# Idle TensorE products between the last steps of a recurrence

## The diff under test

A helper `fill` issues full f32 products of the identity (stationary) with a 128-column piece of a query weight (moving) into the attention's value bank, which nothing reads from there on. They wait for nothing and signal nothing. In the closing stage three are put behind each of eight steps that have no other TensorE work up to the next step (slots 166, 675, 689, 701, 817, 994, 995, 1008; 166 is the 4th of the 32 steps, 675 the 18th). In the tail three follow each of the steps with k = 5, 6, 7 (twelve steps in all), and four follow at each of the eight places s = 33 to 40, behind the last step. At s = 33 to 35 these stand behind the next-to-last tile's turning (TURN), behind the first and behind the second half of its last-layer product (LAST0, LAST1); the last tile's TURN is at s = 41.

```diff
@@ TensorE's program
+            steps_at = CLOSING_AT["BEAT"]["STEP"]
+            others_at = [at for name, slots in CLOSING_AT["PE"].items() for at in slots]
+            quiet = [at for at, then in zip(steps_at, steps_at[1:]) if at > CLOSING_AT["PE"]["PROJ"][0] and not [o for o in others_at if at <= o <= then]]
...
                     general(n, at)
+                    if n == TILES and at in quiet:
+                        fill(3)
...
+            def fill(count):
+
+                for _ in range(count):
+                    pe.matmul(value_bank[:, 0:P], ident[:, :], wqT[:, 0, 0:P], start=True, stop=True, skip_group_check=True)
...
+                others = [what for what in ("OUT", "TURN", "LAST0", "LAST1") if tail_tiles(s, what)]
+                if s < TAIL_STEPS:
+                    fill(0 if others or k in range(1, 5) else 3)
+                elif TAIL_STEPS < s < TAIL_STEPS + STEPS + 1:
+                    fill(4)
```

## What the kernel has to compute

```python
x = layernorm(x + attention(x))        # 16 heads, one key and value head
x = layernorm(x + ternary_ffn(x))      # 256 -> 1024 -> 256, gelu
x = layernorm(x + ssm_and_cell(x))
x = layernorm(x + fp6_linear(x))       # quantised 256 -> 256

def ssm_and_cell(x):                   # N = H = 128
    xn = norm(x) * norm_g + norm_b
    states = A_pow * cumsum((xn @ B_w.T + B_b) / max(A_pow, 1e-8))
    ssm_out = states @ C_w.T + C_b
    def step(h, xt):                   # 512 steps, one after the other
        cat = concatenate([xt, h])
        ff1 = tanh(cat @ ff1_w.T + ff1_b)
        ff2 = tanh(cat @ ff2_w.T + ff2_b)
        t = sigmoid((cat @ ta_w.T + ta_b) * 0.1 + (cat @ tb_w.T + tb_b))
        return ff1 * (1 - t) + t * ff2
    return x + scan(step, ssm_out) @ out_w.T + out_b
```

## Baseline

| | before |
|---|---|
| median of 3 runs | 1732.21 us (1724.11 to 1740.37) |
| profiled execution, its span | 1731.95 us, 1730.2 us |
| PE busy | 1595.8 us, 92% |
| DVE, ACT, POOL busy | 1314.6, 1240.9, 1083.1 us |

### One profiled run, no edit

The page is one execution under the profiler, slowest core; times in us unless marked ns, Lnnn a source line. Parts: engine busy times, 40 slices in busy tenths (PEclk is TensorE's granted clock), DMA queues, the critical chain, the costliest instruction groups (busy, mean ns, idle before and its releaser), DMA issues.

```text
span 1730.2 us, 78853 instructions
## 1 busy us (share of the span) xinstructions
PE 1595.8 (92%) x32657; PEld 1129.0 (65%) x32657; DVE 1314.6 (76%) x2549; ACT 1240.9 (72%) x2343; POOL 1083.1 (63%) x3296
## 2 busy tenths in 40 slices
PE   5869989999999999999999999999999999998665
PEld 4635656676777677777667777677777677766542
DVE  5547777788888888888888888888888888884654
ACT  3426777777788777787777787777888777877321
POOL 5001235677777777777777777777777777777532
PEclk8869999999999999999999999999999999999965
DMA  9965444344433444433344433444433344420010
GB/s 235 189 91 68 63 65 59 45 73 76 76 68 63 62 75 76 75 64 61 68 76 76 75 65 58 70 75 76 76 65 62 66 76 76 76 46 22 24 30 19
DMA packets 133676, 123.75 MB, mean 72 GB/s; under 512 B 19157, under 2 KB 130825, under 8 KB 133321
## 3 DMA queue, kind: packets, MB, share of 16 engines
q1 hardware_dynamic: 129120, 118.45, 39.7%
q10 hardware_dynamic: 4200, 0.27, 0.2%
HBM read 33.73 MB, written 17.83 MB: 30 GB/s over the span
## 4 chain that ended last, share of the span: by engine, by line
PE 58%; ACT 24%; issue 5%; DVE 4%; DMA 4%; SPq 3%; POOL 2%; ACTq 0%; DVEq 0%; POOLq 0%
PE value_bank L908 11%; PE gen_bank L726 10%; PE score_banks L886 10%; ACT probs L1265 6%; PE gen_bank L733 6%; PE gate_bank L941 5%; PE max_banks L716 5%; ACT hT L1248 5%; ACT L1265 4%; ACT L1248 4%; PE gen_bank L724 3%; ACT hhi L1253 2%; ACT x L1198 2%; PE gen_bank L960 2%; PE gen_bank L950 1%
## 5 line engine op out<-in xcount | busy, mean ns | idle before, releaser
L1317 DVE TENSOR_REDUCE nmax<-max_banks 128x2 f32<-128x1024 f32 x512 | 620.7, 1212 | 77.7 <-PE max_banks L718 76.0
L1265 ACT ACTIVATE probs<-score_banks 128x1024 f32<-128x1024 f32 x512 | 522.7, 1021 | 135.1 <-PE score_banks L888 112.1
L908 PE MATMUL value_bank<-probs,vaug 128*32 128x128 f32 x8192 | 327.0, 278 | 1.6 <-ACT probs L1265 1.1
L908 PEld LDWEIGHTS value_bank<-probs,vaug 128*32 128x32 f32 x8192 | 212.6, 110 | 96.6 <-issue 74.1
L886 PE MATMUL score_banks<-qaug,kaug 64*128 64x512 f32 x512 | 249.5, 487 | 24.1 <-ACT probs L1265 17.9
L888 PE MATMUL score_banks<-qaug,kaug 64*128 64x512 f32 x512 | 249.5, 487 | 0.0
L716 PE MATMUL max_banks<-kaug,qaug 62*128 62x512 f32 x512 | 227.3, 444 | 18.6 <-DVE nmax L1317 6.6
L718 PE MATMUL max_banks<-kaug,qaug 62*128 62x512 f32 x512 | 227.4, 444 | 2.7 <-issue 2.7
L1836 POOL TENSOR_TENSOR diff<-gates 128x16 f32<-128x16 f32 x448 | 100.1, 224 | 199.3 <-ACT gates L1271 198.8
L941 PEld LDWEIGHTS gate_bank<-hseq,ghT 128*32 128x32 f32 x10944 | 141.1, 112 | 63.3 <-POOL hseq L1841 35.6
L941 PE MATMUL gate_bank<-hseq,ghT 128*32 128x16 f32 x10944 | 171.2, 185 | 3.8 <-DVE hseq L1452 1.8
(11 more groups left out here) (228 smaller groups left out, 3591.7 us busy)
## 6 DMA issues: line engine op xcount, KB each, us to landing
qstage<-qhalf SPq DMA_DIRECT2D x384, 128.0 KB
qstage<-qhalf SPq DMA_DIRECT2D x128, 112.0 KB
xt<-in_L_attn_x SPq DMA_DIRECT2D x64, 128.0 KB
xk<-in_L_attn_x SPq DMA_DIRECT2D x16, 512.0 KB, 8.2
residual<-x2s SPq DMA_DIRECT2D x64, 128.0 KB
x2f<-residual SPq DMA_DIRECT2D x64, 128.0 KB
out<-x SPq DMA_DIRECT2D x64, 128.0 KB
qaug<-nmT SPq DMA_DIRECT2D x256, 8.0 KB, 1.9
```

What stands on the lines that cost most here:

```text
L908: last = pe.matmul(value_bank[32 * g:32 * g + 32, :].rearrange("p (k t) -> p k t", k=HG)[:, :, u * BLOCK_POS:(u + 1) * BLOCK_POS], vaug[:, ...
L1265: act.activation(probs[:, beat % 2, :, :], score_banks[:, :, :], ACT.Exp).then_inc(exp_done, 1)
L1317: dve.tensor_reduce(nmax[:, m % 2, at:at + 9:8], max_banks[:, :, :], AX_X, ALU.max, negate=True).then_inc(max_taken, 1)
```

## On the chip

Change in run time: -0.32%.

| | before | with the change |
|---|---|---|
| median of 22 runs | 1731.84 us (1724.11 to 1741.39) | 1728.37 us (1715.62 to 1738.03) |
| ratio to before | | 0.9968, interval 0.9954 to 0.9982 |

The kernel is 0.32% faster by the ratio, 1731.84 x 0.0032 = 5.5 us (3.1 to 8.0 by the interval); the two medians as they stand differ by 3.5 us. The two profiled executions differ by only 1.2 us of span, 1730.2 and 1729.0. They can't be compared as wholes: the last copy of the attention output (oT), which stands ahead of all fillers and in code that is the same in both, begins at 1597.3 us before and at 1600.6 us after. So the traces are compared from that copy on, in stretches that end at the starts of ScalarE's tanh of tail steps 0, 8 and 30.

The account below looks back on a forecast made before the run. It took a chain across engines (TensorE's recurrent step, ScalarE's tanh, three VectorE operations) as the bound, with TensorE mostly waiting. Net gain 6 - 1.5 + 1.3 - 0.4 = 5.4 us gave 1727 us, range 1717 to 1737.

Parts of the forecast that it names:

- The chain and its gaps: Recurrent steps: TensorE 0.57 us, starts 1.36 us apart at low clock; 0.43 and 1.22 at full; gap 0.79 us at both.
- How much clock comes back: From 1640 us on: granted clock averages about 0.64, fillers in only 3 of 8 steps, so half of 12 us: 6 us.
- What a full clock is worth: From 1640 us on: 4 us from steps, 4 from last-layer pairs, 4 from input, turning and output products; 12 us at most.
- the prediction's terms for the steps and the last-layer pair: At full clock from 1640 us: 0.14 us for each of some 28 steps, about 1 us for each last-layer pair.
- Fillers at the low clock: Between steps: three fillers take 1.5 us at the low clock and overrun the gap by 0.7 us.
- the case in which the whole change fails: Clock stays low; twelve groups overrun by 0.7 us each, last 24 by 6 us, others 3 us: 1742 us.
- Eight fillers ahead of the next-to-last tile's product: Four behind the next-to-last turn and four between the last-layer halves delay a wanted product, costing about 1.5 us.
- The last 24 fillers: From 1714.85 to 1720.49 us: about 6 us of fillers in 5.6 us; lifted clock gives 1.3 us back on the very last products.

## Looking back

### Why the prediction was right, and where its sum was not

The prediction was 1727 us, 5.4 us below before, range 1717 to 1737 and most likely within 1%. Measured: 1728.4 us, 5.5 us below by the ratio and 3.5 us by the two medians. The total was right, and so was the mechanism, a shorter chain at a higher clock. The sum agreed partly by luck: a loss of 1.9 us was missing from it, and two of its charges were together 1.0 us too large.

The main cause of the gain is TensorE's granted clock over the tail's steps 8 to 30, where three idle products (fillers) follow three steps of every eight. It rose from 0.71, a mix of the 1.2 and 2.4 GHz levels, to 1.00, and the stretch fell from 32.2 us to 29.0 us. With only these twelve groups behind the tail's steps, and no fillers before or after, it was 29.0 us too, and from the last attention copy to the end that kernel was 3.0 us shorter than before; the whole change is 4.5 us shorter. In four executions with these fillers it took 29.0 us each time, in four without full-size fillers in the tail's steps 32.1 to 33.4 us. Shrunk to 32 weight columns and 16 moving columns, the same number of fillers at the same places left the clock at 0.71 and the stretch at 32.1 us. The Trainium skill (TensorE: Matmul & The Clock Gate, "What's actually happening") says that the throttled level is the default and that activity releases it; this case's traces agree: between tail step 30 and the last tile's turning the clock was 0.50 while TensorE was busy for 4.23 of 12.7 us, and 1.00 once fillers made that 11.05 of 12.2 us.

Point by point:

- **The chain and its gaps.** The prediction read a step as 0.43 us of TensorE and a gap of 0.79 us, starts 1.22 us apart at the full clock and 1.36 us at the low one. This held: with the change the starts stand 1.22 us apart at the full clock, and where three fillers of 0.86 us stand between two steps, 1.24 us (the steps that begin at 1688.34 and 1689.58 us).
- **How much clock comes back.** It counted on half of the way from a low to a full clock, partly since the fillers stand in only 3 of 8 steps. The fillers did more than that: the clock was 0.95 in the closing stage (0.82 before), 1.00 from tail step 8 to the last tile's turning (0.71 and 0.50 before) and 0.82 from there on (0.50); only tail steps 0 to 8 stayed at 0.64.
- **What a full clock is worth.** It put at most 12 us on it, as the way from a clock that is low throughout, and noted that the kernel before averaged about 0.64 there (0.61 in its trace from 1640 to 1730 us, so some 22% of that time was already at the full level, and 9.4 of the 12 us were left to win). That was somewhat too large. With eight more fillers in the one long gap the clock was 1.00 through the tail up to the last tile's turning, and the whole from the last attention copy on was 126.4 us, 6.5 us below the 132.9 us of before, with 0.9 us of cost still in it: about 7.4 us. One reason shows in the starts of tanh. In the kernel before, from tail step 23 to 29, at the low clock, they stood 1.36, 1.61, 1.36, 1.60, 1.61 and 1.35 us apart, with the change, at the full one, 1.22 or 1.23 us each. The two intervals behind them took 1.38 and 2.03 us at either clock. So eight steps with their output, turning and last-layer products won 1.6 us, where the prediction's terms for the steps and the last-layer pair alone make 2.1 us.
- **Fillers at the low clock.** It knew the mechanism (about 1.5 us for three, an overrun of 0.7 us) but kept it for the case in which the whole change fails, and put nothing for it into the sum. It happened in one part of a kernel that gained as a whole: TensorE stood still for 2 us at the start of the tail, about 2 us after that its clock fell and stayed low for some 10 us, and the three fillers behind each of steps 5 and 6 took 1.58 us on the chain. Steps 0 to 8 took 14.3 us instead of 12.4, a loss of 1.9 us: 0.65 us of it between steps 5 and 6, 1.0 us between steps 7 and 8. In two other kernels with the same fillers there they took 13.7 and 13.1 us. With the 2 us filled by eight more products they took 12.2 us and the clock did not fall.
- **Eight fillers ahead of the next-to-last tile's product.** It charged 1.5 us. Leaving them out shortened the stretch from tail step 30 to the end by 0.9 us: the right sign and place, too large. Part of the first four hides behind the 0.39 us copy between turning and product.
- **The last 24 fillers.** It put them at about 6 us in a gap of 5.6 us, an overrun of 0.4 us. They took 5.52 us and left TensorE 0.30 us idle: no overrun. The last tile's turning and product were expected to give 1.3 us back; from the start of the turning to the end the time fell from 9.7 to 8.5 us, 1.2 us.

In sum: closing stage 1.5 us less, steps 0 to 8 1.9 us more, steps 8 to 30 3.2 us less, the rest 1.7 us less. That is 4.5 us in the two traces, inside the 3.1 to 8.0 us of the measured ratio. In the prediction's own terms, as an estimate: the clock gave about 6.1 us where 6 were counted (1.5 + 3.2 + 0.5 up to the last tile's turning, and the 0.9 that the eight fillers took back), less the missing 1.9 us, less 0.9 instead of 1.5 us, plus 1.2 instead of 1.3 us, less nothing instead of 0.4 us. That the 6 us came out is luck in part: half of a value that was too large, where more than half came back. Why so few fillers suffice, and what of their work counts, was not tried.

### What to carry to other kernels

Idle products between the links of a chain pay where they fit the gap at the full clock and the clock can be kept there; a few can be enough (here twelve groups of three gave 3 us). Look for the longest time in which TensorE stands still ahead of such fillers: here eight more in a 2 us gap were worth another 1 to 2 us by the traces, because the fillers behind it otherwise ran at the low clock and overran. In the eight steps behind that gap the fillers gained nothing at either clock (12.2 us at best, 12.2 to 12.6 without any), so placing none there is the other thing to try. Keep them off places where a wanted product follows at once, and read a gain this small from stretches of the trace that start behind the scatter of the rest of the kernel, not from the end time of one execution.

### What the runs showed of the hardware

A short standstill went ahead of a fall of the clock: TensorE was busy 0.05 us between 1664 and 1666 us with work right before and behind it, and the granted clock was 0.50 from about 1668 us on. In the execution without the eight fillers ahead of the next-to-last tile's product the same standstill lay between 1668 and 1670 us (0.00 us busy), and the clock was 1.00 to 1672 us, 0.67 in the next 2 us and then 0.50. With that time filled the fall was not there; it is one execution. Three fillers took 1.58 us in the low stretch and 0.86 us at the full clock, close to two to one, while a recurrent step, 24 small products, took 0.57 and 0.43 us. At the full clock the chain was exact to the hundredth (28.97 to 28.99 us for steps 8 to 30 in four executions), while at mixed clock the same stretch spread over 1.4 us: a part of the scatter between executions without full fillers there lies in when the clock changes its level. A larger one, 17 us between the earliest and the latest start of the last attention copy, lies ahead of all that this change touches and was not looked into.
